# Graph attention with residual norm: six sorting groups, border steps moved, and the one-hot written as upper halves of f32 words

## What was changed

It makes six groups of the five, with sizes 140, 110, 130, 160, 160 and 150. VectorE writes the one-hot in bf16 straight into the upper halves of the words of `oneh`, an f32 tile with four buffers whose lower halves are zeroed once; the transposes read those halves with a stride, the final matmuls read the words as f32, and ScalarE's copy from `ohb` to `oneh` is gone. The comparison's order is now (u, n) instead of (n, u). The copy of the sums to SBUF (`lower`) and TensorE's matmuls of `pick` (`choice`) are put before the tile's work where they followed it, and some start and end steps are moved.

```diff
-    LS = (3, 4, 4, 4)
+    LS = (3, 4, 4, 4, 4)
-    GC = [140, 110, 140, 190, 270]
+    GC = [140, 110, 130, 160, 160, 150]
...
-                    + ["pay", "pair0", "pair1", "pair2", "count", "base0", "base1", "bounds"]
+                    + ["pair0", "pair1", "pair2", "pay", "count", "base0", "base1", "bounds"]
...
-        project_after = {"mark3": ("lift",), f"tally{len(ROUNDS[0]) - 1}": (0,), "count": (1,), "base1": (2,),
+        project_after = {"mark3": ("lift", 0), f"tally{len(ROUNDS[0]) - 1}": (1,), "base1": (2,),
                          "table": (3, 4, 5, 6)}
...
-        PLAN.append(("sort", 0, V0[0], V0[0] + 2))
-        PLAN.append(("piece", "choose", 0))
-        PLAN.append(("sort", 0, V0[0] + 2, V0[1]))
-        for name in ("differ", "turn", "pick"):
+        PLAN.append(("sort", 0, V0[0], V0[1]))
+        for name in ("choose", "lower", "differ", "turn", "choice", "pick"):
             PLAN.append(("piece", name, 0))
...
-            ranked = round(count * (12 * GC[g] + 1000) / (34 * GC[g] + 1000))
+            ranked = round(count * (105 * GC[g] + 12000) / (365 * GC[g] + 12000))
...
             PLAN.append(("iters", m, g, [tuple(range(V0[g] + a, V0[g] + b)) for a, b in zip(at, at[1:])]))
+            PLAN.append(("piece", "lower", g))
             m = plan_iters(m + count - ranked, 1)
-            PLAN.append(("piece", "differ", g))
-            PLAN.append(("piece", "turn", g))
+            for name in ("differ", "turn", "choice"):
+                PLAN.append(("piece", name, g))
             m = plan_iters(m, 1)
             PLAN.append(("piece", "pick", g))
...
-        iota_t = sb("iota_t", [P, P, U], bf16)
+        iota_t = sb("iota_t", [P, P], bf16)
...
-        ohb = sb("ohb", [P, 4, P, U], bf16)
-        oneh = sb("oneh", [P, 2, U, P], f32)
+        oneh = sb("oneh", [P, 4, U, P], f32)
+        upper = oneh[:, :, :, :].rearrange("p i u n -> p (i u n)").bitcast(bf16)
+        upper = upper.rearrange("p (i u n h) -> p i u n h", i=4, u=U, h=2)[:, :, :, :, 1]
...
+            nc.gpsimd.memset(oneh[:, :, :, :], 0.0).then_inc(s_zero, 1)
...
-                    pe.wait_ge(s_onf, n + 1)
...
-                        last = nc.tensor.matmul(to, oneh[:, nm % 2, u, :], wv[:, nm % 2, u, :],
+                        last = nc.tensor.matmul(to, oneh[:, nm % 4, u, :], wv[:, nm % 2, u, :],
...
-                                                   ohb[:, nm % 4, :, u], ident_bf[:, :])
+                                                   upper[:, nm % 4, u, :], ident_bf[:, :])
...
-                n, nm = m + 1, (mm + 1) % R
-                if there(n):
-                    wait(act, s_res, n - 1)
-                    act.wait_ge(s_one, n + 1)
-                    nc.scalar.activation(oneh[:, nm % 2, :, :], ohb[:, nm % 4, :, :].rearrange("p n u -> p u n"),
-                                         ACT.Copy).then_inc(s_onf, 1)
...
+            def root(j):
+                a, b = PARTS[j][0] * PC, PARTS[j][1] * PC
+                act.wait_ge(s_var, j + 1)
+                nc.scalar.activation(std[:, a:b], var[:, a:b], ACT.Sqrt).then_inc(s_std, 1)
+            root(0)
             for j, (a, b) in enumerate(PARTS):
-                act.wait_ge(s_var, j + 1)
-                nc.scalar.activation(std[:, a * PC:b * PC], var[:, a * PC:b * PC], ACT.Sqrt).then_inc(s_std, 1)
...
+                        if j + 1 < len(PARTS) and i == b - 1 and k == PC - 2:
+                            root(j + 1)
...
-                        wait(dve, s_onf, n - 3)
-                        nc.vector.tensor_tensor(ohb[:, nm % 4, :, :], iota_t[:, :, :],
-                                                loc_s[:, bass.ds(n * U, U)].unsqueeze(1).to_broadcast([P, P, U]),
+                        wait(dve, s_res, n - 3)
+                        nc.vector.tensor_tensor(upper[:, nm % 4, :, :],
+                                                iota_t[:, :].unsqueeze(1).to_broadcast([P, U, P]),
+                                                loc_s[:, bass.ds(n * U, U)].unsqueeze(2).to_broadcast([P, U, P]),
                                                 ALU.is_equal).then_inc(s_one, 1)
```

More of the change, by code:

```diff
@@ L228, in gnn @@
         kv = sb("kv", [P, R, U, 2 * D], f32)
-        ohb = sb("ohb", [P, 4, P, U], bf16)
         onehT = sb("onehT", [P, 2, U * P], f32)
-        oneh = sb("oneh", [P, 2, U, P], f32)
+        oneh = sb("oneh", [P, 4, U, P], f32)
+        upper = oneh[:, :, :, :].rearrange("p i u n -> p (i u n)").bitcast(bf16)
+        upper = upper.rearrange("p (i u n h) -> p i u n h", i=4, u=U, h=2)[:, :, :, :, 1]
         T1 = TS[0] + 1
-        iota_d = oneh[:, :, :, :].rearrange("p i u n -> p (i u n)").bitcast(f16)[:, 0:T1 * KD]
+        iota_d = kv[:, :, :, :].rearrange("p r u d -> p (r u d)")[:, 9 * PC * D:].bitcast(f16)[:, 0:T1 * KD]
         iota_d = iota_d.rearrange("p (t c) -> p t c", c=KD)
@@ L322, in gnn @@
         s_one = sem("s_one")
-        s_onf = sem("s_onf")
         s_ot = sem("s_ot")
@@ L411, in _ @@
             load_x(1, xc[:, 1], s_x[1])
-            sp.dma_start(src_i[:, GC[0]:EC], src_rows[:, GC[0]:EC]).then_inc(s_src[1], 16)
             sp.dma_start(dst_i[:, :], dst.rearrange("(p c) -> p c", c=EC)).then_inc(s_dst, 16)
@@ L418, in _ @@
             sp.dma_start(xlast[0:LASTB, :], x[(NB - 1) * P:N, :]).then_inc(s_xl, 16)
+            sp.dma_start(src_i[:, GC[0]:EC], src_rows[:, GC[0]:EC]).then_inc(s_src[1], 16)
             kv_rows = kv_dram.rearrange("(i b p) d -> i p b d", p=P, b=PC)
@@ L639, in tiles @@
                     unit(*sort)
-            follow(pe, tiles, unit, {"lift": transpose_x, "project": project, "count": count, "table": table, "turn": turn, "pick": pick,
+            follow(pe, tiles, unit, {"lift": transpose_x, "project": project, "count": count, "table": table, "turn": turn, "choice": pick,
                                      **{f"tally{r}": lambda g, r=r: tally(g, r) for r in range(max(len(r) for r in ROUNDS))}})
@@ L649, in _ @@
             nc.scalar.activation(iota_d, iota_f[:, 0:T1].unsqueeze(2).to_broadcast([P, T1, KD]), ACT.Copy)
-            nc.scalar.activation(iota_t[:, :, :], iota_f[:, 1:P + 1].unsqueeze(2).to_broadcast([P, P, U]),
-                                 ACT.Copy).then_inc(s_wide, 1)
+            nc.scalar.activation(iota_t[:, :], iota_f[:, 1:P + 1], ACT.Copy).then_inc(s_wide, 1)
             def copy_xt(i):
@@ L697, in tally, with lower @@
                                      ACT.Copy).then_inc(s_tev, 1)
-            def differ(g):
+            def lower(g):
                 w = TS[g] + 1
@@ L738, in tiles @@
                     unit(*sort)
-            follow(act, tiles, unit, {"lift": copy_xt, "project": project, "differ": differ, "turn": turn,
+            follow(act, tiles, unit, {"lift": copy_xt, "project": project, "lower": lower, "turn": turn,
                                       **{f"tally{r}": lambda g, r=r: tally(g, r) for r in range(max(len(r) for r in ROUNDS))}})
             act.wait_ge(s_wv, NBT)
+            def root(j):
[3 more added lines that the diff above has]
+            root(0)
             for j, (a, b) in enumerate(PARTS):
-                act.wait_ge(s_var, j + 1)
-                nc.scalar.activation(std[:, a * PC:b * PC], var[:, a * PC:b * PC], ACT.Sqrt).then_inc(s_std, 1)
                 act.wait_ge(s_inv, j + 1)
@@ L994, in differ @@
                 if g == 0:
-                    dve.wait_ge(s_zero, 1)
+                    dve.wait_ge(s_zero, 2)
                 for i, cum in enumerate((cum_a, cum_b)):
```

## The computation

```python
# x: (6250, 96) f32; src, dst: 106250 edges (self loops included), sorted by dst; 4 heads of 24
q = (x[src] @ qW).reshape(e, 4, 24)
k = (x[dst] @ kW).reshape(e, 4, 24)
v = (x[dst] @ vW).reshape(e, 4, 24)
exp_s = exp(clip(einsum('ehd,ehd->eh', q, k), -10, 10))
norms = segment_sum(exp_s, src)[src]
res = segment_sum((exp_s / (norms + 1e-8))[:, :, None] * v, src).reshape(6250, 96)
y = layernorm(x + (x + res))
```

## Where the time went without the edit

| what | before |
|---|---|
| time, median of 3 runs | 1392.9 us |
| the profiled execution's own time | 1393.83 us |
| its span | 1392.0 us |
| TensorE matmul busy | 1074.6 us (77%) |
| VectorE busy | 1012.9 us (73%) |
| GpSimd busy | 928.7 us (67%) |
| ScalarE busy | 690.1 us (50%) |
| mean granted TensorE clock | 0.703 of full speed |

### Its profile

How to read it: one execution, slowest core, us unless ns; L and a number is a source line. 1 busy time by engine, 2 the same in 40 slices (tenths; PEclk the granted TensorE clock), 3 DMA queues, 4 the chain that set the end, 5 groups by cost and what they waited for, 6 DMA issues and landing times.

```text
span 1392.0 us, 23222 instructions
## 1 busy us (share of the span) xinstructions
PE 1074.6 (77%) x6510; PEld 962.6 (69%) x6511; DVE 1012.9 (73%) x2885; ACT 690.1 (50%) x1464; POOL 928.7 (67%) x912
## 2 busy tenths in 40 slices
PE   7876777588777888876788988778888888888870
PEld 5755675577666778765677867677777777777760
DVE  7978887898699978588887777565555555555557
ACT  5842682269621699522289999232222222222224
POOL 1217775777677776567776657477777777777762
PEclk9985697669975689877579999885555555555555
DMA  5202222222222222222222212422222222222222
GB/s 157 80 12 78 69 69 59 74 69 68 64 65 68 67 68 65 55 61 77 69 67 57 63 53 66 117 78 79 77 79 79 77 78 79 77 78 79 79 66 69
DMA packets 68425, 100.58 MB, mean 72 GB/s; under 512 B 33528, under 2 KB 54005, under 8 KB 68335
## 3 DMA queue, kind: packets, MB, share of 16 engines
q0 software_dynamic: 42240, 86.56, 22.8%
q1 hardware_dynamic: 26094, 12.94, 3.4%
HBM read 92.23 MB, written 7.22 MB: 71 GB/s over the span
## 4 chain that ended last, share of the span: by engine, by line
DVE 24%; POOL 24%; ACT 20%; issue 15%; PE 14%; DVEq 2%; DMA 1%; SPq 0%; POOLq 0%; ACTq 0%
POOL kv L475 23%; ACT steps_m L682 14%; DVE acc L1041 4%; PE ps_r L623 3%; PE ps_q L609 3%; ACT oneh L733 3%; PE ps_a L595 2%; DVE place_m L942 2%; PE ps_b L595 2%; ACT onehT L727 2%; DVE place_m L946 2%; DVE prod L1059 2%; DVE steps_m L800 2%; DVEq L392 1%; DVE kb_m L933 1%
## 5 line engine op out<-in xcount | busy, mean ns | idle before, releaser
L475 POOL DMA_INDIRECT kv<-kv_table,dst_s x880 | 907.2, 1031 | 391.2 <-issue 353.7
L609 PE MATMUL ps_q<-qt,onehT 128*128 x1760 | 348.0, 369 | 101.6 <-ACT onehT L727 96.8
L609 PEld LDWEIGHTS ps_q<-qt,onehT 128*128 128x128 f32 x1760 | 318.9, 274 | 131.1 <-issue 129.0
L623 PE MATMUL ps_r<-wv,oneh 128*128 128x100 f32 x1752 | 353.1, 374 | 72.2 <-DVE wv L1068 71.2
L623 PEld LDWEIGHTS ps_r<-wv,oneh 128*128 128x128 f32 x1752 | 321.9, 278 | 92.4 <-DVE wv L1068 76.9
L682 ACT ACTIVATE steps_m<-iota_f,pos_t 125x361 f16<-125x361 f32 (+4 forms) x794 | 341.2, 523 | 15.9 <-PE ps_b L595 12.0
L1041 DVE TENSOR_TENSOR acc<-acc,ps_r 128x100 f32 x876 | 222.5, 254 | 69.4 <-issue 32.6
L595 PE MATMUL ps_a<-steps_m,place_m 125*128 125x361 f16 (+4 forms) x794 | 212.0, 302 | 60.4 <-ACT steps_m L682 57.9
L720 ACT ACTIVATE wv<-clipped 128x20 f32<-128x20 f32 x176 | 38.0, 216 | 426.3 <-DVE clipped L1086 421.2
L1059 DVE TENSOR_TENSOR prod<-ps_q,kv 128x480 f32<-128x480 f32 x176 | 115.1, 654 | 162.7 <-DMA kv<-kv_table,dst_s 159.3
L727 ACT ACTIVATE onehT<-ps_t 128x640 f32<-128x640 bf16 x176 | 123.2, 700 | 188.5 <-PE ps_t L635 183.3
(11 more groups left out here) (196 smaller groups left out, 645.3 us busy)
## 6 DMA issues: line engine op xcount, KB each, us to landing
kv<-kv_table,dst_s POOLq DMA_INDIRECT x880
kv_table<-kv SPq DMA_DIRECT2D x7, 672.0 KB, 3.7
acc<-in_x_dram SPq DMA_DIRECT2D x6, 336.0 KB, 5.5
steps_m<-in_x_dram SPq DMA_DIRECT2D x6, 336.0 KB, 5.4
out_dram<-kv SPq DMA_DIRECT2D x6, 336.0 KB
dst_i<-in_dst_dram SPq DMA_DIRECT2D x1, 415.0 KB
src_i<-in_src_dram SPq DMA_DIRECT2D x1, 346.7 KB
acc<-in_x_dram SPq DMA_DIRECT2D x1, 288.0 KB, 4.6
```

The costliest lines, as they stand in the source:

```text
L475: nc.gpsimd.indirect_dma_start(kv[:, nm, u, :], None, kv_dram, bass.IndirectOffsetOnAxis(ap=dst_s[:, n * U + u:n * U + u + 1], axis=0)).th ...
L609: last = nc.tensor.matmul(ps_q[nm % 2][:, u * D:(u + 1) * D], onehT[:, nm % 2, u * P:(u + 1) * P], qt[:, bass.ds(blks[u], 1), :].rearrange ...
L623: last = nc.tensor.matmul(to, oneh[:, nm % 2, u, :], wv[:, nm % 2, u, :], start=True, stop=True)
```

## Measured

The edit saved 3.9% of the run time.

The changed kernel takes 1340.91 us (median of four runs, 1338.68 to 1342.86) against 1394.84 us before (four runs, 1390.77 to 1398.35): a ratio of 0.9614, 95% interval 0.958 to 0.9647, so 54 us or 3.9% faster. The profiled execution of the changed kernel has a span of 1341.1 us at a mean granted clock of 0.707, as before (0.703).

A forecast was written before the change was run, and what follows sets the result against it. Two stages were taken to bound the kernel: sorting sharing the engines, then GpSimd's gathers. Start 96, sorting stretch 890, 50 tiles at 6.31 (316) and tail 42 gave 1344 us; predicted 1343 us, range 1308 to 1376.

The forecast's parts named there:

- the full ScalarE: Sort of the fifth group, kernel before: ScalarE busy 96.68 of 100 us; sorting shares the engines from 97.6 to 889.2 us.
- The last stretch: After the last group is sorted: GpSimd's gathers set the pace, 50 tiles at 6.31 us, 316 us.
- VectorE work saved in that stretch: Last stretch: VectorE busy 57%, ScalarE 28%, so work saved on either was claimed to be worth nothing.
- The strided comparison: VectorE's one-hot comparison in each tile: 640 strided elements priced as 1280 packed, 823 ns against 557, 0.27 us more.
- Taking the 920 ns copy off ScalarE and making the groups narrower: Sorting stretch: one copy less a tile and shorter steps of the last groups, both helping where ScalarE is full.
- The sum by VectorE: Sorting stretch: 484 us for 126 tiles plus sorting work make 770 us; at 86.5% busy, 890 us, 7.06 a tile.
- The borders hold VectorE up less: Sorting stretch: gathers stood 33.8 us at four borders; less holding up by ScalarE and borders lifts VectorE from 81% to 86.5%.
- The way to a slower time: Sorting stretch about 1000 us if waits keep VectorE at 81% or less; end near 1460 us; slower given 0.07.

## Afterwards

### Why the prediction was right: the size was, several of its grounds were not

The forecast was 1343 us, the median measured 1340.9. The cause of the gain is that the gathers on GpSimd no longer stall: 82 us of idle beyond the fixed 0.30 us a gather became 4 us, and 27 us of that were given back because a gather takes 1062 ns on the mean where it took 1031. They stalled because tiles ran late while ScalarE was full with its copies and with the steps of wide groups, so that the eight buffers which the gathers fill did not come free: in the kernel with five groups and the new plan, the packed comparison and its copy alone bring the stalls from 2 to 40 us and the time from 1336.1 to 1361.1 us. The forecast had the full ScalarE and the pace of the gathers at the end right; that its sum came within 3 us is in part luck, as the points on VectorE below show.

- **The last stretch goes at the pace of the gathers, 6.31 us a tile, and 50 tiles are left for it.** Right, but for 3 us: 319.3 us for 50 tiles, 6.39 us each, against a forecast of 316 us.
- **VectorE work saved in that stretch is worth nothing.** This step failed. With the packed comparison and ScalarE's copy put back on the changed kernel, the same stretch runs at 6.31 us a tile and the kernel takes 1325.9 us, 15.0 us less; 14.7 us of that are shorter gathers, about 4 in this stretch and 11 while groups are sorted. VectorE's spare time there does not matter, but a gather that begins inside a VectorE operation with two SBUF operands, and not at its very end, waits for it: at 1118.52 us a gather began 0.32 us into the 0.87 us comparison and took 1.34 us instead of 0.95. A reduction of one operand, added at the same place, slowed none; a multiply of two slowed all seven gathers that began 0.15 us into it, and the gathers of a tile took 6.48 us beside the multiplies, 6.35 beside the reductions. The Trainium skill, "SBUF — State Buffer", in "SBUF: two separate sides", says that VectorE and GpSimd share a port pair under an exclusive lock, which a VectorE operation with two SBUF inputs takes against a GpSimd operation that reads SBUF. The added multiply (1.31 us beside it) and reduction (0.95 us) agree.
- **The strided comparison costs 0.27 us more.** It measured 0.32 us (879 ns against 557). The Trainium skill, "VectorE: DVE Perf Modes", in "Mode 2×_1P", asks for 16-bit operands at step 1 for two elements a cycle. The trace agrees: without it 640 elements took longer than 1280 packed ones (818 ns). The new comparison gives it up twice, in the output of every second 16-bit word and in the operand that repeats a local row 128 times; what each costs alone no run shows.
- **Taking the 920 ns copy off ScalarE and making the groups narrower both help where ScalarE is full.** Right for each without the other, wrong for the two together. On the old kernel the new one-hot alone brings 32 us and the new plan (order of the pieces and more tiles for the sorts) alone 34; together, with the old five groups, the kernel takes 1336.1 us. Six groups on top of these bring nothing (1340.9), while on the new plan with the copy they bring 35 us (1361.1 to 1325.9). So with six groups and the new plan the copy costs nothing at all: six groups and the one-hot are two ways to remove the same stalls, and the one-hot is the one that slows the gathers.
- **The sum by VectorE: 770 us of work at 86.5% busy, 890 us for the sorting stretch.** Measured: 781 us at 88.5% in 882.9 us. The number held by luck: VectorE does not set it, and its 86.5% came from no row. The gathers ran back to back, 631 at 1.095 us (690.98 / 631) and 0.30 us of issue, which is 880 us. VectorE's share is what it came to at that pace; that the 7.06 us a tile predicted from it lie near the measured 7.01 has no ground in the forecast.
- **The borders hold VectorE up less.** The 33.8 us are gone, but not by the order of the border steps alone: with the old order put back into the changed kernel no border stalled, and the kernel took 1348.7 us. On the old plan the new one-hot by itself took 33 us of border stalls down to 10, so what fits is that a border stalled where tiles were late already.
- **The way to a slower time: a tile's own chain of waits at 81% busy.** It did not come: no tile was late for its gathers.

What stays open: how the plan's remaining 24 us are split between the order of the border pieces and that of the ranking and projection pieces; neither was tried alone. The edits at start and end are no part of it as far as the traces show: in the kernel with the plan alone the first gather starts at 101.4 us where it started at 97.6, and what follows the last gather takes 40.5 us where it took 41.0. Open too is why a gather of the sorting stretch takes 1.10 us with six groups as with five, although the same sorting is spread over 115 more gathers.

### What to carry to other kernels

Find the engine that issues without a gap and count its stalls: a change is worth the stalls it removes there, less what it adds to that engine's own operations, and once there are no stalls a second remedy for them only brings its costs. So test the parts of a change each with the others in place; here two parts worth over 30 us each alone made 59 us together, and with six groups one of them cost 15 us. An idle engine's work is free only if it holds nothing that the pacing engine needs.

### What the runs showed of the hardware

- A gather issued by GpSimd took 0.95 us and was followed by 0.30 us of issue; begun inside a VectorE operation with two SBUF operands it took 1.31 to 1.34 us in the gathers shown, and ended 0.79 us after the comparison, 0.81 after the multiply. Begun 0.01 us after the comparison's start (1125.16 us) it took 0.94. In the changed kernel none of the 52 gathers that began inside the reduction to `score`, of one SBUF operand, took over 0.95 us, and all 59 that began inside the `place_m` multiply of L985, of two, took 1.3 us or more.
- A gather begun 0.06 us before a row of 24 one-operand comparisons (uint16 to f16, 2.69 us together, at 750.93 us) took 2.88 us.
- In a sort of the changed kernel gathers took 1.58 us where they began with one `place_m` multiply of 0.82 us (at 305.51, 311.15 and 316.77 us). Gathers such as these bring the mean to 1.10 us while groups are sorted, against 0.97 in the last stretch, and so a tile of five to 7.0 us against 6.39.
- ScalarE at 100 of 100 us stalled no gather in the kernel with five groups and no copy, while at 99.36 it did in the one with the copy: a full engine is no sign by itself that the pace is lost.
